# First kernel block: token chunks overlapped on VectorE, key ones written in two parts, first maxima turned early, narrow constant products

## What was changed

The chunks' steps on VectorE are put in another order, and VectorE scales two of the four tiles of a chunk. Chunks 1 to 3 are loaded with four consecutive rows per partition (the order of the keys changes, and the values change with it). GpSimd writes the ones of key group 0 first, and those of groups 1 to 3 after the second chunk's keys are copied; its parameter loads are issued after the last chunk has landed. Scores of units 8 and 9 and the turning and copying of the first maxima move into the first block. The wide constant products at the end of the first block go from 9 to 3; two stand at the end of it, and two narrow ones behind each of eight half steps in the first four units of the second block.

```diff
@@ -52,8 +52,9 @@
 FINISHED = (slice(0, 4), slice(4, 6), slice(6, 8))
 FIRST_HEADS = {1: (0, 0), 2: (0, 1), 3: (1, 0), 4: (1, 1)}
 FIRST_SQUARES = {7: (0, 0), 9: (0, 1), 11: (1, 0), 13: (1, 1)}
-IDLE_EACH, IDLE_LAST, IDLE_SEAM = 2, 9, 2
+IDLE_EACH, IDLE_LAST, IDLE_SEAM, IDLE_UNITS, IDLE_HALF = 2, 3, 3, 4, 2
 LOW_PIECE = 256
+XN_ACT = 2
 VCOL = GD + 1
 MLOW = HROWS // 2
 
...
@@ -238,18 +239,19 @@
...
         def _(sp):
             for j in range(CHUNKS):
-                sp.dma_start(xin[:, j], x_all[j * BUF:(j + 1) * BUF].rearrange("(t p) d -> p t d", p=P)).then_inc(x_in[j], 16)
+                order = "(t p) d -> p t d" if j == 0 else "(p t) d -> p t d"
+                sp.dma_start(xin[:, j], x_all[j * BUF:(j + 1) * BUF].rearrange(order, p=P)).then_inc(x_in[j], 16)
             for share in range(SHARES):
                 cols = slice(share * INNER, (share + 1) * INNER)
                 sp.dma_start(weights["w_raw"][:, cols], lqkv[0, :, cols]).then_inc(weights["w_in"][share], 16)
...
@@ -260,28 +262,38 @@
             sp.wait_ge(a_xt, 1)
             sp.dma_start(XS[0:half, 0:BUF], XT[0:half, 0:BUF]).then_inc(xs_in, 16)
             sp.dma_start(XS[half:, 1:BUF + 1], XT[half:, 0:BUF]).then_inc(xs_in, 16)
-            sp.wait_ge(g_const, 4 * HGROUPS + 1)
+            sp.wait_ge(g_const, 4)
             for c in range(CHUNKS):
                 for piece in KEY_PARTS:
                     sp.wait_ge(*((a_khi, c + 1) if piece[1] == 0 else (v_klo, c + 1)))
                     move_keys(sp, 0, piece, ks, ksplit, k_chunk[c], slice(c * BANK, (c + 1) * BANK))
+            sp.wait_ge(g_const, 10)
             for piece in KEY_PARTS:
                 move_keys(sp, 1, piece, ks, ksplit, k_in[1])
 
         @block.gpsimd
         def _(pool):
             piece = SEQ // 4
-            for g in range(HGROUPS):
+
+            def ones(g):
                 for c in range(4):
                     pool.memset(ks[:, g, c * piece:(c + 1) * piece].bitcast(F32), 1.0).then_inc(g_const, 1)
+
+            ones(0)
             pool.memset(vs[:, :, :, GD:VCOL], 1.0).then_inc(g_const, 1)
+            pool.wait_ge(x_in[CHUNKS - 1], 16)
             for name, src in sources.items():
                 pool.dma_start(params[name][:], src).then_inc(par, 16)
-            pool.wait_ge(g_const, 4 * HGROUPS + 1)
+            pool.wait_ge(g_const, 5)
             pool.wait_ge(xs_in, 32)
             pool.wait_ge(cst_in, 64)
             pool.tensor_tensor(XS[half:, BUF - OWN:BUF - OWN + 1], XS[half:, BUF - OWN:BUF - OWN + 1],
-                               params["keepcol"][half:], ALU.mult).then_inc(g_xs, 1)
+                               params["keepcol"][half:], ALU.mult).then_inc(g_const, 1)
+            pool.wait_ge(g_const, 6)
+            pool.wait_ge(a_khi, 2)
+            for g in range(1, HGROUPS):
+                ones(g)
+            pool.wait_ge(g_const, 4 * HGROUPS + 2)
 
         @block.vector
         def _(dve):
...
@@ -307,24 +319,37 @@
                 dve.tensor_scalar(first["center"][:], ident[:], -1.0 / DIM, None, ALU.add).then_inc(v_const, 1)
                 dve.tensor_copy(first["ident_b"][:], ident[:]).then_inc(v_const, 1)
 
-            def centered(j):
+            def sums(j):
                 dve.wait_ge(x_in[j], 16)
                 dve.tensor_reduce(mean[:, j], xin[:, j], AX.X, ALU.add).then_inc(v_sum, 1)
+
+            def means(j):
                 dve.wait_ge(v_sum, 2 * j + 1)
                 dve.tensor_scalar(mean[:, j], mean[:, j], 1.0 / DIM, None, ALU.mult).then_inc(v_sum, 1)
+
+            def centered(j):
                 dve.wait_ge(v_sum, 2 * j + 2)
                 dve.tensor_tensor(xin[:, j], xin[:, j], mean[:, j].unsqueeze(2).broadcast_to(wide),
                                   ALU.subtract).then_inc(v_xc, 1)
 
-            def variance(j):
+            def square_sums(j):
                 dve.wait_ge(a_sq, j + 1)
                 dve.tensor_reduce(var[:, j], sq[:, j % 2], AX.X, ALU.add).then_inc(v_var, 1)
+
+            def variances(j):
                 dve.wait_ge(v_var, 2 * j + 1)
                 dve.tensor_scalar(var[:, j], var[:, j], 1.0 / DIM, EPS, ALU.mult, ALU.add).then_inc(v_var, 1)
 
             def inverse(j):
                 dve.wait_ge(a_std, j + 1)
                 dve.reciprocal(rstd[:, j], std[:, j]).then_inc(v_rstd, 1)
+
+            def normalized(j):
+
+                dve.wait_ge(v_rstd, j + 1)
+                for t in range(XN_ACT, BUFT):
+                    last = dve.tensor_scalar(xin[:, j, t], xin[:, j, t], rstd[:, j, t:t + 1], None, ALU.mult)
+                last.then_inc(v_xn, 1)
 
             def query_rows(b):
                 pair = slice(2 * b, 2 * b + 2)
...
@@ -355,10 +380,11 @@
 
             zeros()
             for i in range(CHUNKS + 1):
-                for stage, j in ((variance, i - 1), (centered, i), (inverse, i - 1)):
+                for stage, j in ((sums, i), (square_sums, i - 1), (means, i), (variances, i - 1), (centered, i),
+                                 (inverse, i - 1), (normalized, i - 1)):
                     if 0 <= j < CHUNKS:
                         stage(j)
-                    if i == CHUNKS and stage is variance:
+                    if i == CHUNKS and stage is variances:
                         low_keys(0)
                 if i == 0:
                     from_identity()
...
@@ -367,11 +393,11 @@
             reduce(0)
             low_keys(2)
             low_keys(3)
-            reduce(1)
-            query_rows(1)
-            for u in range(2, UNITS):
+            for u in range(1, UNITS):
                 reduce(u)
-                if u == UNITS // 2:
+                if u == 1:
+                    query_rows(1)
+                if u == 5:
                     split_first_x()
             dve.wait_ge(first["v_const"], 1)
             negated_maxima(dve, 0, part, nmax, mcols, maxima)
...
@@ -398,7 +424,7 @@
 
             def normalized(j):
                 act.wait_ge(v_rstd, j + 1)
-                for t in range(BUFT):
+                for t in range(XN_ACT):
                     last = act.activation(xin[:, j, t], xin[:, j, t], ACT.Copy, scale=rstd[:, j, t:t + 1])
                 last.then_inc(a_xn, 1)
 
...
@@ -442,11 +468,14 @@
             save_values(3)
             split_weights(2)
             act.preload_act_table_set("natural_log_exp_and_others")
+            act.wait_ge(p_maxt, 1)
+            act.activation(qs[0:2 * HROWS, 0, :], ps[0:2 * HROWS, VBANK[0], 0:OWN], ACT.Copy).then_inc(a_max, 1)
 
         @block.tensor
         def _(pe):
             def turn(j):
                 pe.wait_ge(a_xn, j + 1)
+                pe.wait_ge(v_xn, j + 1)
                 for t in range(BUFT):
                     last = pe.transpose(keybank[j][:, t * P:(t + 1) * P], xin[:, j, t], ident[:])
                 last.then_inc(p_xt, 1)
...
@@ -461,8 +490,8 @@
                 last.then_inc(p_q, 1)
 
             def scores(u):
-                c, t = u // OWNT, u % OWNT
-                if t == 0:
+                n, c, t = (0, u // OWNT, u % OWNT) if u < UNITS else (1, u % UNITS, 0)
+                if n == 0 and t == 0:
                     pe.wait_ge(k_chunk[c], 16 * len(KEY_PARTS))
                 if u == 0:
                     pe.wait_ge(v_qlo, 1)
...
@@ -470,10 +499,21 @@
                     pe.wait_ge(v_klo, u + 1)
                 need(pe, v_max, u - SRING + 1)
                 for jj in range(2):
-                    rows = slice(jj * HROWS, (jj + 1) * HROWS)
+                    first_row = (2 * n + jj) * HROWS
+                    rows = slice(first_row, first_row + HROWS)
                     last = pe.matmul(ps_s[:, u % SRING, jj, :], qs[rows, 0, t * P:(t + 1) * P],
                                      ks[rows, 0, c * BANK:(c + 1) * BANK], start=True, stop=True)
                 last.then_inc(p_max, 1)
+
+            def turn_maxima():
+
+                pe.wait_ge(maxima[3], 1)
+                rows, bank = slice(0, 2 * HROWS), ps[:, VBANK[0], :]
+                pe.matmul(bank[:, 0:OWN], ident_r[rows, :], qs[rows, 0, :], start=True, stop=False, skip_group_check=True)
+                for t in range(OWNT):
+                    last = pe.matmul(bank[rows, t * P:(t + 1) * P], mcols[:, 0, t].rearrange("p j m -> p (j m)").bitcast(F32),
+                                     ident[:], start=False, stop=True, skip_group_check=True)
+                last.then_inc(p_maxt, 1)
 
             def values(c):
                 pe.wait_ge(*((v_qlo, 1), (v_klo, 3), (v_klo, 4), (v_qlo, 2))[c])
...
@@ -509,10 +549,14 @@
             values(3)
             pe.wait_ge(a_v, 1)
             pe.wait_ge(a_khi, 1)
-            for u in range(4, UNITS):
+            for u in range(4, UNITS + SRING):
                 scores(u)
-                keep_clock(ps[:, VBANK[0], :], IDLE_EACH)
+                if u < UNITS + SRING - 1:
+                    keep_clock(ps[:, VBANK[0], :], IDLE_EACH)
             keep_clock(ps[:, VBANK[0], :], IDLE_LAST)
```

(52 more changed lines are left out.)

## The computation

```python
xn = layernorm(x)                                  # x: (1, 2048, 128)
s = attention(xn, Wv, Wk, Wq, Wo, bo)              # 16 heads of 8, softmax over all 2048 keys
g = silu(six_layers(xn))                           # windowed attention (16 heads of 64, window 32) and a GELU layer, 6 times
return x + s * g

# attention
energy = einsum('nqhd,nkhd->nqkh', queries, keys)
attention = softmax(energy / sqrt(8), axis=2)
out = einsum('nqkh,nkhd->nqhd', attention, values).reshape(n, s, e) @ Wo + bo
```

## The kernel as it stood

| | before |
|---|---|
| time, median of 3 | 518.53 us |
| profiled execution, its own time | 520.19 us |
| span of the slowest core in it (core 2) | 518.3 us |
| spans of the eight cores | 513.4 to 518.3 us |
| mean granted TensorE clock of core 2 | 0.981 |
| busy: TensorE matmul, weight load | 471.3 us, 350.1 us |
| busy: VectorE, ScalarE, GpSimd | 434.5, 435.7, 262.2 us |

### Profiler output for the unedited kernel

One profiled execution on the slowest core, in us unless ns is written; L12 is line 12 of the kernel. 1 busy time (PEld: TensorE's weight loads), 2 busy tenths in 40 slices (PEclk: granted clock), 3 DMA queues, 4 the chain that ended last, 5 costly groups with the idle time before them and its releaser, 6 DMA issues. The chain is left out here.

```text
span 518.3 us, 14146 instructions; the slowest of 8 cores (513.4 to 518.3 us)
## 1 busy us (share of the span) xinstructions
PE 471.3 (91%) x5047; PEld 350.1 (68%) x5047; DVE 434.5 (84%) x905; ACT 435.7 (84%) x891; POOL 262.2 (51%) x244
## 2 busy tenths in 40 slices
PE   0698999999799999999989699999999999999974
PEld 0364444455478877888867578787878888887763
DVE  7697999994799899988969799989989998999652
ACT  2864888997789998999969989899999999988663
POOL 9007000004677754776635877556766766665500
PEclk9997999999999999999999999999999999999995
DMA  7447800000034421422630236313433232333210
GB/s 201 136 107 193 284 3 3 1 1 1 18 107 124 98 73 37 123 79 63 194 82 3 73 92 209 84 31 95 124 80 137 77 84 55 116 83 82 55 30 10
DMA packets 24148, 44.65 MB, mean 86 GB/s; under 512 B 4944, under 2 KB 8800, under 8 KB 23792
## 3 DMA queue, kind: packets, MB, share of 16 engines
q1 hardware_dynamic: 22880, 41.90, 29.0%
q0 software_dynamic: 480, 1.40, 0.9%
q10 hardware_dynamic: 720, 0.46, 0.4%
HBM read 19.23 MB, written 0.13 MB: 37 GB/s over the span
## 5 line engine op out<-in xcount | busy, mean ns | idle before, releaser
L1034 POOL TENSOR_TENSOR rotn<-rot,rnorm 128x512 f32<-128x512 f32 x82 | 85.0, 1047 | 44.6 <-ACT rnorm L1266 41.2
L1030 POOL TENSOR_TENSOR rot<-rot 128x512 f32<-128x512 f32 x40 | 51.2, 1279 | 62.5 <-DVE rot L1084 62.3
L716 ACT ACTIVATE prob<-ps_e 128x512 f32<-128x512 f32 x128 | 69.3, 596 | 7.2 <-PE ps_e L804 5.5
L642 DVE TENSOR_REDUCE part<-banks 128x2 f32<-128x1024 f32 x56 | 66.1, 1221 | 5.6 <-PE banks L761 5.2
L1286 ACT ACTIVATE kT<-turns,halves 128x512 f32<-128x512 f32 x84 | 53.5, 695 | 9.6 <-PE turns L1345 8.5
L1356 PE MATMUL banks<-w_hi,x_hi 128*128 128x512 f32 x120 | 56.4, 470 | 4.4 <-issue 3.8
L1084 DVE TENSOR_TENSOR rot<-banks,tab 128x256 f32<-128x256 f32 x156 | 57.9, 412 | 0.0
L1081 DVE TENSOR_TENSOR rot<-banks,tab 128x512 f32<-128x512 f32 x78 | 53.2, 682 | 4.1 <-POOL tab L1017 2.2
L1345 PE MATMUL turns<-ident,rotn 128*128 128x128 f32 x328 | 47.2, 276 | 7.6 <-POOL rotn L1034 5.6
L1023 POOL TENSOR_TENSOR rot<-rot 128x512 f32<-128x512 f32 x38 | 48.0, 1281 | 4.4 <-DVE rot L1084 4.4
L1356 PE MATMUL banks<-w_hi,x_lo 128*128 128x512 f32 x120 | 47.4, 395 | 0.0
(11 more groups left out here) (180 smaller groups left out, 1130.6 us busy)
## 6 DMA issues: line engine op xcount, KB each, us to landing
big<-big SPq DMA_DIRECT2D x120, 128.0 KB, 2.3
w_raw<-in_lqkv SPq DMA_DIRECT2D x18, 512.0 KB, 4.1
big<-big SPq DMA_DIRECT2D x80, 64.0 KB, 2.0
wo_sb<-in_lwo SPq DMA_DIRECT2D x6, 512.0 KB, 5.3
w_sb<-in_lw SPq DMA_DIRECT2D x6, 384.0 KB, 5.7
ks<-w_hi SPq DMA_DIRECT2D x6, 256.0 KB, 5.6
w_sb<-in_lw SPq DMA_DIRECT2D x6, 192.0 KB, 5.9
xin<-in_x_all SPq DMA_DIRECT2D x4, 256.0 KB, 6.5
```

The lines of the kernel that those rows point to most:

```text
L642: dve.tensor_reduce(part[:, n % 2, i // CHUNK, :, i % CHUNK:i % CHUNK + 1], ps_s[:, u % SRING], AX.X, ALU.max).then_inc(v_max, 1)
L716: act.activation(prob[:, u % PSLOTS], ps_e[:, ESLOT["exp", u] % ERING], ACT.Exp, scale=GD ** -0.5).then_inc(a_exp, 1)
L1030: pool.tensor_tensor(rot[:, 1, HEADS[h]], rot[:, 1, HEADS[h]], rot2[:, 1, HEADS[h]], ALU.add).then_inc(g_addk[h], 1)
L1034: pool.tensor_tensor(rotn[:, part, HEADS[h]], rot[:, part, HEADS[h]], rnorm[:, part, HEADS[h]].unsqueeze(2).broadcast_to([P, PAIRS, HD]), ...
```

## On the chip

Run time went up by 1.2%.

The changed kernel takes 526.14 us (median of 4 runs, 525.93 to 527.39) beside 518.91 us before: ratio 1.012, 95% interval 1.007 to 1.017. It is slower, by less than 2%. Some executions of every kernel here were disturbed for reasons outside it, and the ratios and comparisons leave them out.

What follows compares the result with a forecast made beforehand. The prediction took the prologue's VectorE-ScalarE chunk chain, which nothing else can start before, and the seam with its half clock as limits: 518.5 - 3.8 (head) - 1.0 (seam and clock) = 513.7, rounded down to 513.5 us, range 510.0 to 516.8 us.

Steps and rivals of the forecast that it cites:

- 3.8 us off the head, since GpSimd's writes hold up VectorE: Prologue: only a quarter of GpSimd's ones-writes stay ahead of the chunks, ending before the first lands; 3.8 us saved.
- which the forecast named as a risk: Prologue: other cores may have had less of the hold-up and then set the end nearer to 516 us.
- Nothing for the shared scaling and the new order of the chunk steps: Prologue: ScalarE's 1.26 us per chunk halve, VectorE gets about 0.5 us in place of 0.6 us waits; given nothing.
- The seam 1.5 us shorter, by turning the first maxima in the first block: First maxima to first exponential: about 1 us turning, 0.4 us copy, 0.8 us block change remain, some 1.5 us less.
- The prediction's counterweight: Second block's start: VectorE's first reductions start 1.2 us later, set against the shorter seam.
- The narrow products may hold the clock: Behind the seam: sixteen products at about 0.13 us add 2.1 us to TensorE; seam and clock together gain 1.0 us.
- The forecast's way to a slower time: Behind the seam: clock falls anyway, idle products run at half speed, later GpSimd writes delay VectorE; about 521 us, slower 0.05.

## Looking back

### Why the prediction was wrong

Forecast were 513.5 us, a gain; measured 526.14 us, a loss of 1.2%. Three words are used below. The head is the time up to the first score maxima, the seam the time from there over the change of block to the first exponential, and the pairs of heads the time from the first exponential to the last.

**The main cause is the sixteen narrow constant products in the first four units of the second block.** Put alone into the kernel before, they took it to 527.6 us, ratio 1.014; taken out of the changed kernel, they left it at 518.0 and 518.6 us, level with the kernel before. They act in the stretch behind the seam in which TensorE's granted clock is 0.50 (1.2 GHz), in two ways.

First, their own cost at that clock. The timeline of core 3 after the change; L859 are transposed scores, L810 scores of a later pair of heads, L789 the narrow products, L876 the products with the values, L763 the exponentials:

```profile
45.51 1.04 PE L876 MATMUL bank_o<-prob,vs 128*9 128x256 f32 x8
...
46.48 0.79 PE L810 MATMUL banks<-ks,qs 32*128 32x512 f32 x2
...
46.49 0.58 PE L859 MATMUL ps_e<-qs,ks 32*128 32x256 f32 x2
...
47.20 0.80 PE L789 MATMUL bank_o<-qs,ident_r 128*128 128x256 f32 x2
...
47.93 0.58 PE L859 MATMUL ps_e<-qs,ks 32*128 32x256 f32 x2
...
48.44 0.80 PE L789 MATMUL bank_o<-qs,ident_r 128*128 128x256 f32 x2
48.54 1.08 ACT L763 ACTIVATE prob<-ps_e 128x512 f32<-128x512 f32 x2 [2.57 <-PE ps_e L859]
...
49.16 1.04 PE L876 MATMUL bank_o<-prob,vs 128*9 128x256 f32 x8
...
50.87 1.04 PE L876 MATMUL bank_o<-prob,vs 128*9 128x256 f32 x8
...
51.84 0.79 PE L810 MATMUL banks<-ks,qs 32*128 32x512 f32 x2
...
51.85 0.79 PE L859 MATMUL ps_e<-qs,ks 32*128 32x256 f32 x4
...
52.57 1.04 PE L876 MATMUL bank_o<-prob,vs 128*9 128x256 f32 x8
```

From L876 at 45.51 us to the next at 49.16 us a unit with four narrow products takes 3.65 us; from 50.87 to 52.57 us one without takes 1.70 us. ScalarE waits 2.57 us for its next scores. TensorE sets the pace here, so what the products add is paid in full: (3.65 - 1.70) / 4 = 0.49 us each. The rows show two parts of it. Each pair of narrow products holds TensorE for 0.72 or 0.73 us (47.20 to 47.93, 48.44 to 49.16 us). And they part score products that otherwise overlap: without them all four L859 go beside the two L810, in 0.72 us (51.85 to 52.57 us); with them the second two go by themselves, 0.51 us more (47.93 to 48.44 us). Over the stretch: cores with 10.2 us at half clock need 92.5 to 92.8 us from the first exponential to the last with these products, and 88.8 to 88.9 us without, so the products cost 3.9 us there. On core 5 after the change, one of these, eight of the sixteen run after the fall of the clock, and 8 x 0.49 = 3.9 us.

Second, the stretch gets longer. With narrow products it was 10.2 to 23.9 us on all 32 cores of four profiled kernels; without, it was 3.4 to 6.8 us on 26 cores of another four and 10.2 to 20.5 us on six. Cores with 23.9 us need 97.6 or 97.7 us between the exponentials, some 5 us more than those with 10.2 us. Taking the narrow products out of the changed kernel took 5.9 us off this time on the mean of the cores. An estimate from these numbers gives 3.9 us to the first way and the other 2.0 us to the second. The slowest core, which sets the time, had 23.9 us.

Why the clock stays down longer is open. TensorE is shown full (4.00 of 4 us) through all of it, though the ends of its products are modelled, and more work on it did not bring the clock back. Nor did it keep the clock: with the narrow products alone in the kernel before, core 1 shows TensorE full from 40 to 44 us at full clock, and the clock falls at 44.4 us, where it fell at 44.1 us without them. The Trainium skill ("TensorE: Matmul & The Clock Gate", part 1, on the HAM clock gate) says that "the default state is throttled, and activity releases the throttle". By that rule the added products should, if anything, have kept the clock or restored it; the runs here show the opposite sign, 19.2 us at half clock with these products alone against 5.5 us before, on the mean of eight cores, and the measurement decides.

**The steps of the prediction, one by one.**

- *3.8 us off the head, since GpSimd's writes hold up VectorE.* The 3.95 us multiply is gone (0.17 us), and the head got 3.0 us shorter on the mean of the cores. But the size was read from one core, which the forecast named as a risk. The slowest case of this multiply on two cores of the kernel before, first core 2, then core 3:

```profile
L314 DVE TENSOR_SCALAR mean<-mean x4: 169/210/3946, 4.8 to 17.9; 128x4 f32<-128x4 f32 x4
```

```profile
L314 DVE TENSOR_SCALAR mean<-mean x4: 170/170/598, 5.3 to 15.1; 128x4 f32<-128x4 f32 x4
```

  (min/median/max in ns.) Only on cores 0 and 2 did it take 3 us or more (3.05 and 3.95 us); on the other six it took at most 1.03 us. After the change none took more than 0.29 us. The Trainium skill ("GPSIMD Engine Reference", key points) says that GpSimd shares its SBUF interfaces with VectorE and contends with VectorE instructions in a 2-port mode or with two SBUF inputs. The long cases agree with the sharing, as they start inside GpSimd's writes and end with them (8.71 us against 8.68 us on core 2); whether this multiply is in such a mode no run shows, and six cores with the same program lost 1 us or less. The writes that the change put later, from 20.20 us on, held up no reduction: VectorE's beside them take 1.23 us as before.
- *Nothing for the shared scaling and the new order of the chunk steps.* Missed. The first maxima come 2.3 us earlier also on the six cores without a long hold-up (36.6 us to 34.3 us on their mean), more than the 1 us or less that these lost to it. On core 3 the steps that scale the sums of the first and the last chunk to means started 9.8 us apart before and 7.6 us apart now.
- *The seam 1.5 us shorter, by turning the first maxima in the first block.* It got 1.1 us longer. The timeline after:

```profile
35.22 0.38 PE L512 MATMUL psA<-qs,ident_r 64*128 64x256 f32 x1
...
36.22 0.38 ACT L472 ACTIVATE qs<-psA 64x256 fp32r<-64x256 f32 x1 [5.03 <-PE psA L514]
...
37.51 0.48 DVE L738 MEMSET bank_o<- 128x512 f32 x1 [2.98 <-PEq L217]
...
37.91 3.42 DVE L687 TENSOR_REDUCE part<-banks 128x2 f32<-128x1024 f32 x3
...
39.12 0.50 PE L810 MATMUL banks<-ks,qs 32*128 32x512 f32 x2 [0.57 <-DVE part L687]
39.13 0.38 PE L859 MATMUL ps_e<-qs,ks 32*128 32x256 f32 x2
...
39.70 1.08 ACT L763 ACTIVATE prob<-ps_e 128x512 f32<-128x512 f32 x2 [3.10 <-PE ps_e L859]
```

  The copied maxima are ready at 36.60 us. The second block begins at 37.3 us, and the second half of the first unit's scores stands on TensorE behind a score unit that waits for VectorE's first reduction there (L810); so the first exponential waits until 39.70 us. Without the narrow products and with that half put ahead of the wait, the seam took 3.5 us instead of 5.5 us, but the time stayed at 518.1 us. So a shorter seam did not bring the end nearer. The prediction's counterweight, VectorE's first reductions 1.2 us later, was too small: they start 3.55 us after the maxima, 1.36 us in the kernel before, so 2.2 us later. That they set the pace is left by elimination and not shown. On cores with 6.8 us at half clock, seam and pairs of heads together take 93.2 to 93.6 us with this arrangement and no narrow products, and 92.4 to 92.7 us before, 0.8 to 0.9 us more.
- *The narrow products may hold the clock; one costs 0.13 us, so a unit takes about as long as at the half clock, and seam and clock together gain 1.0 us.* This is the step that failed. It set the full-clock price of the products against the half-clock price of the rest, as if the clock would hold. The products did not hold it, and at half clock a unit with them took 3.65 us, against 1.70 us without. The price was too low at full clock too: on core 1, with the narrow products alone, a pair holds TensorE for 0.43 us there (40.62 to 41.05 us), 0.22 us each. The forecast's way to a slower time had this mechanism, with 521 us; it left out that the stretch itself grows, to 23.9 us on the slowest core.

**Where the gain of the head went.** In the changed kernel without the narrow products the head is 2.6 us shorter than before on the mean of the cores, the seam 1.2 us, the pairs of heads 0.5 us and the rest 0.2 us longer, and so the mean span only 0.8 us shorter. With the changes before the first maxima alone (order of the chunk steps, shared scaling, the ones in two parts, the loads) the ratio was 0.998 (0.995 to 1.001), though the head was 2.9 us shorter. There the mean span fell by 1.2 us; 1.5 us came back behind the pairs of heads, with short falls of the clock on some cores, and the slowest core had 17 us at half clock. That a shorter head moves which core meets which fall of the clock is a reading of one profiled execution, not shown.

### What to carry to other kernels

Price filler work on TensorE at the clock it will meet when it fails to hold the clock, and look at which products it will part: where the engine is full at half clock, each filler product is paid in full, 0.49 us here for a product priced at 0.13 us. Read a suspected hold-up on every core before booking it; here it was 3.8 us on the profiled core and 1 us or less on most. And when work is moved ahead of a change of block, look at every engine that must start again behind it: here the first exponential came 1.9 us earlier and the time did not move.

### What the runs showed of the hardware

- TensorE's granted clock stayed at 0.50 for 24 us with TensorE shown busy in every microsecond of it, between 40 and 66 us of the span, on two of eight cores after the change and on three of eight with the narrow products alone. In the second case it fell at 44.4 us on core 1, after TensorE was shown full from 40 to 44 us at full clock. Cores of one program in one execution differed from 10.2 to 23.9 us.
- Nine wide constant products ahead of the seam in place of three did not keep the clock: it fell at 40.1 to 42.7 us against 39.5 to 42.2 us, 0.8 us later on the mean of the cores, while the seam got 1.4 us longer.
- A narrow product pair (128x128 by 128x256) between score products of 32 rows held TensorE for 0.43 us at full clock and 0.72 us at half clock. At half clock it also parted four score products that otherwise took 0.72 us together, which cost 0.51 us more.
- The same multiply over 4 columns beside the same GpSimd writes took from 0.17 to 3.95 us on different cores of one execution.
